# Expert layers of a transformer stack: the hidden products of a slot tile in two halves, and one dense token tile fewer per layer

## The diff under test

DENSE becomes 3 in layer 1 and 1 in layer 3, so there are 33 and 37 slot tiles. A tile's first products are made as two parts (hidden chunks 0 and 1, then the rest), each in a bank of its own that holds gate and up side by side in layer 3, with a signal for each part; the activation, the multiply and the second products follow part by part. In the second products the load of the expert's number comes ahead of the wait for the hidden values. VectorE scales the result of tile i-1 ahead of the copies for i+2. In layer 3 the multiply of the first dense item is ahead of the router's copy of the totals. Left out here are a change to a bias addition, which now splits a group of 4 tiles where the dense ones end, and the counts of the signals.

```diff
@@ -1335,7 +1335,7 @@
         s.close(16 * N_DMA * n_experts // unroll)
 
 
-DENSE = {1: 4, 3: 2}
+DENSE = {1: 3, 3: 1}
 SLOT_TILES = {k: (T - n) * TOP + E - 1 for k, n in DENSE.items()}
 MAX_TILES = max(SLOT_TILES.values())
 ROW = C + 2
@@ -1454,8 +1454,12 @@
         ps = net.ps(ctx, f"moe_ps{k}", 7)
         route_ps = w.route_ps[:, 0, :]
         xt_ps = lambda i: ps[:, i % 2, 0:P]
-        up_ps = lambda i: ps[:, 2 + i % 2, :]
-        gate_ps = lambda i: ps[:, 4 + i % 2, :]
+        halves = ((0, 2), (2, NU))
+        half_ps = lambda i, q: ps[:, 2 + 2 * q + i % 2, :]
+        wide_of = lambda q: (halves[q][1] - halves[q][0]) * P
+        gate_ps = lambda i, q: half_ps(i, q)[:, 0:wide_of(q)]
+        up_ps = lambda i, q: half_ps(i, q)[:, wide_of(q):2 * wide_of(q)] if gated else half_ps(i, q)[:, 0:wide_of(q)]
+        height = lambda q: sizes[halves[q][1] - 1]
         down_ps = lambda i: (route_ps if i % 2 else ps[:, 6, :])[:, 0:C]
         dense_bank = lambda n, j=0: ps[:, 2 * n + j if gated else n, :]
         ddown_ps = ps[:, 6, :]
@@ -1557,25 +1561,26 @@
             def up(i):
                 pe.wait_ge(xt_copied.sem, xt_copied.at(i + 1))
                 pe.wait_ge(staged.sem, staged.at(i + 1))
-                if i >= 2:
-                    pe.wait_ge(hidden_ready.sem, hidden_ready.at(i - 1))
-                for n, m in enumerate(sizes):
-                    cols = slice(n * P, n * P + P)
-                    if gated:
-                        pe.matmul(gate_ps(i)[0:m, cols], stage[:, i % 2, n * P:n * P + m], xt[:, i % 2, :], start=True, stop=True)
-                        last = pe.matmul(up_ps(i)[0:m, cols], stage[:, i % 2, hidden + n * P:hidden + n * P + m], xt[:, i % 2, :],
-                                         start=True, stop=True)
-                    else:
-                        last = pe.matmul(up_ps(i)[:, cols], stage[:, i % 2, cols], xt[:, i % 2, :], start=True, stop=True)
-                last.then_inc(up_ready.sem, 1)
+                for q, (lo, hi) in enumerate(halves):
+                    if i >= 2:
+                        pe.wait_ge(hidden_ready.sem, hidden_ready.at(2 * (i - 2) + q + 1))
+                    for n in range(lo, hi):
+                        m, cols = sizes[n], slice((n - lo) * P, (n - lo + 1) * P)
+                        if gated:
+                            pe.matmul(gate_ps(i, q)[0:m, cols], stage[:, i % 2, n * P:n * P + m], xt[:, i % 2, :], start=True, stop=True)
+                        c = int(gated) * hidden + n * P
+                        last = pe.matmul(up_ps(i, q)[0:m, cols], stage[:, i % 2, c:c + m], xt[:, i % 2, :], start=True, stop=True)
+                    last.then_inc(up_ready.sem, 1)
 
             def down(i):
-                pe.wait_ge(hidden_ready.sem, hidden_ready.at(i + 1))
                 if i >= 2:
                     pe.wait_ge(scaled.sem, scaled.at(i - 1))
                 e = pe.value_load(owner_of[0:1, i:i + 1], min_val=0, max_val=E - 1)
-                for n, m in enumerate(sizes):
-                    last = pe.matmul(down_ps(i), hid[0:m, i % 2, n, :], w.down[0:m, e, n, :], start=(n == 0), stop=(n == NU - 1))
+                for q, (lo, hi) in enumerate(halves):
+                    pe.wait_ge(hidden_ready.sem, hidden_ready.at(2 * i + q + 1))
+                    for n in range(lo, hi):
+                        m = sizes[n]
+                        last = pe.matmul(down_ps(i), hid[0:m, i % 2, n, :], w.down[0:m, e, n, :], start=(n == 0), stop=(n == NU - 1))
                 last.then_inc(down_ready.sem, 1)
 
             if gated:
@@ -1651,19 +1656,20 @@
                     ac.wait_ge(comb_t_ready.sem, comb_t_ready.at(1))
                     ac.copy(comb_t[:, :], route_ps).then_inc(comb_t_copied.sem, 1)
             for i in range(ST):
-                ac.wait_ge(up_ready.sem, up_ready.at(i + 1))
-                if gated:
-                    if i >= 2:
-                        ac.wait_ge(hidden_ready.sem, hidden_ready.at(i - 1))
-                    ac.activation(act[:, i % 2, 0:full, :].rearrange("p n s -> p (n s)"), gate_ps(i)[:, 0:full * P], ACT.Silu)
-                    ac.activation(act[0:w.rem, i % 2, full, :], gate_ps(i)[0:w.rem, full * P:NU * P], ACT.Silu).then_inc(gate_ready.sem, 1)
-                else:
-                    if i >= 2:
-                        ac.wait_ge(down_ready.sem, down_ready.at(i - 1))
-                    for n in range(NU):
-                        last = ac.activation(hid[:, i % 2, n, :], up_ps(i)[:, n * P:(n + 1) * P], ACT.Gelu,
-                                             bias=stage[:, i % 2, hidden + n:hidden + n + 1])
-                    last.then_inc(hidden_ready.sem, 1)
+                for q, (lo, hi) in enumerate(halves):
+                    ac.wait_ge(up_ready.sem, up_ready.at(2 * i + q + 1))
+                    if gated:
+                        if i >= 2:
+                            ac.wait_ge(hidden_ready.sem, hidden_ready.at(2 * (i - 2) + q + 1))
+                        ac.activation(act[0:height(q), i % 2, lo:hi, :].rearrange("p n s -> p (n s)"), gate_ps(i, q)[0:height(q), :],
+                                      ACT.Silu).then_inc(gate_ready.sem, 1)
+                    else:
+                        if i >= 2 and q == 0:
+                            ac.wait_ge(down_ready.sem, down_ready.at(i - 1))
+                        for n in range(lo, hi):
+                            last = ac.activation(hid[:, i % 2, n, :], up_ps(i, q)[:, (n - lo) * P:(n - lo + 1) * P], ACT.Gelu,
+                                                 bias=stage[:, i % 2, hidden + n:hidden + n + 1])
+                        last.then_inc(hidden_ready.sem, 1)
             wait_returned(ac)
             load_results(ac, 1)
 
@@ -1776,18 +1782,21 @@
...
             def stage_weights(i):
                 if i >= 2:
-                    ve.wait_ge(up_ready.sem, up_ready.at(i - 1))
+                    ve.wait_ge(up_ready.sem, up_ready.at(2 * (i - 1)))
                     if not gated:
-                        ve.wait_ge(hidden_ready.sem, hidden_ready.at(i - 1))
+                        ve.wait_ge(hidden_ready.sem, hidden_ready.at(2 * (i - 1)))
                 e = ve.value_load(owner_of[0:1, i:i + 1], min_val=0, max_val=E - 1)
                 ve.tensor_copy(stage[:, i % 2, :], w.up[:, e, :]).then_inc(staged.sem, 1)
 
@@ -1798,17 +1807,17 @@
                     ve.tensor_copy(token[:, i:cuts[c + 1]], xs[:, i:cuts[c + 1], TOK]).then_inc(tokens_made.sem, 1)
                 ve.wait_ge(xt_ready.sem, xt_ready.at(i + 1))
                 if i >= 2:
-                    ve.wait_ge(up_ready.sem, up_ready.at(i - 1))
+                    ve.wait_ge(up_ready.sem, up_ready.at(2 * (i - 1)))
                 ve.tensor_copy(xt[:, i % 2, :], xt_ps(i)).then_inc(xt_copied.sem, 1)
 
             def multiply(i):
-                ve.wait_ge(gate_ready.sem, gate_ready.at(i + 1))
                 if i >= 2:
                     ve.wait_ge(down_ready.sem, down_ready.at(i - 1))
-                ve.tensor_tensor(hid[:, i % 2, 0:full, :].rearrange("p n s -> p (n s)"),
-                                 act[:, i % 2, 0:full, :].rearrange("p n s -> p (n s)"), up_ps(i)[:, 0:full * P], ALU.mult)
-                ve.tensor_tensor(hid[0:w.rem, i % 2, full, :], act[0:w.rem, i % 2, full, :], up_ps(i)[0:w.rem, full * P:NU * P],
-                                 ALU.mult).then_inc(hidden_ready.sem, 1)
+                for q, (lo, hi) in enumerate(halves):
+                    m = height(q)
+                    flat = lambda ap: ap[0:m, i % 2, lo:hi, :].rearrange("p n s -> p (n s)")
+                    ve.wait_ge(gate_ready.sem, gate_ready.at(2 * i + q + 1))
+                    ve.tensor_tensor(flat(hid), flat(act), up_ps(i, q)[0:m, :], ALU.mult).then_inc(hidden_ready.sem, 1)
 
             def scale(i):
                 ve.wait_ge(down_ready.sem, down_ready.at(i + 1))
@@ -1817,13 +1826,13 @@
                 ve.tensor_scalar(res[:, i % 3, :], down_ps(i), xs[:, i, WGT:WGT + 1], None, ALU.mult).then_inc(scaled.sem, 1)
 
             choose()
+            if gated:
+                dense_multiply(0)
             copy_totals()
             weigh()
             place()
             weigh_rows()
             combine()
-            if gated:
-                dense_multiply(0)
             for s in range(len(items)):
                 if gated and s + 1 < len(items):
                     dense_multiply(s + 1)
@@ -1839,10 +1848,12 @@
             for i in range(ST):
                 if gated:
                     multiply(i)
+                if i:
+                    scale(i - 1)
                 if i + 2 < ST:
                     stage_weights(i + 2)
                     copy_xt(i + 2)
-                scale(i)
+            scale(ST - 1)
 
     def gather(ve, g):
 
```

(24 more changed lines are left out.)

## The program it belongs to

```python
# layer 1
logits = jnp.einsum('bsd,ed->bse', x, w_router)
top_logits, idx = jax.lax.top_k(logits, K)              # K = 2
router_weights = jax.nn.softmax(top_logits, axis=-1)
h = jax.nn.gelu(jnp.einsum('eud,bsd->bseu', w_up, x) + b_up[None, None], approximate=False)
y = jnp.einsum('edu,bseu->bsed', w_down, h) + b_down[None, None]
out = jnp.einsum('bskd,bsk->bsd', jnp.take_along_axis(y, idx[..., None], axis=2), router_weights)
# layer 3
def _ffn(x, gw, uw, dw):
    return jax.nn.silu(x @ gw.T) * (x @ uw.T) @ dw.T
...
probs = jax.nn.softmax(xf @ gate_w.T, axis=-1)
topw, topi = jax.lax.top_k(probs, TOP_K)                # TOP_K = 2
topw = topw / (topw.sum(-1, keepdims=True) + 1e-20)
...
return (shared + routed).reshape(B, S, H)
```

## Where the time went without the edit

| quantity | value |
|---|---|
| time before, median of 3 | 1688.77 us (1688.74 to 1693.43) |
| profiled execution: time, span | 1692.49 us, 1690.7 us |
| mean granted TensorE clock | 0.857 of full |
| busy PE / DVE / ACT / POOL | 1296.4 / 1073.6 / 782.9 / 388.4 us |
| layer 1, slot tiles, 745 to 808 us: busy PE, DVE, ACT | 60.91, 28.78, 33.32 of 63 us, granted clock 1.00 |
| layer 3, slot tiles, 1576 to 1665 us: busy PE, DVE, ACT | 78.04, 52.34, 17.96 of 89 us, granted clock 1.00 |
| slot loads L1482 | first issued at 714.3 us (layer 1), the last of layer 3 at 1543.6 us; 2.6 / 5.8 / 9.7 us to landing (min, median, max) |

### Profiler output for the unedited kernel

One profiled execution on the slowest core, in us unless ns is written; L12 is line 12 of the kernel. 1 busy time (PEld: TensorE's weight loads), 2 busy tenths in 40 slices (PEclk: granted clock), 3 DMA queues, 4 the chain that ended last, 5 costly groups with the idle time before them and its releaser, 6 DMA issues. The chain is left out here.

```text
span 1690.7 us, 49024 instructions
## 1 busy us (share of the span) xinstructions
PE 1296.4 (77%) x19728; PEld 792.5 (47%) x19728; DVE 1073.6 (64%) x3470; ACT 782.9 (46%) x1360; POOL 388.4 (23%) x611
## 2 busy tenths in 40 slices
PE   4699999554999996989339999966877946189883
PEld 2144445331444445779213444444467832158782
DVE  5588884456788865234578888742654673754564
ACT  3156666341566665435414666663653532332122
POOL 3211110123111111514351111110230011433232
PEclk9599999655899997999676999978877977669996
DMA  3322220314222202111232222114221000122002
GB/s 104 109 78 77 79 76 12 114 36 133 74 79 80 80 28 109 59 40 33 74 121 78 83 83 85 42 19 26 105 34 21 0 3 0 59 86 81 18 27 81
DMA packets 80169, 106.78 MB, mean 63 GB/s; under 512 B 28890, under 2 KB 62346, under 8 KB 78832
## 3 DMA queue, kind: packets, MB, share of 16 engines
q1 hardware_dynamic: 58507, 61.37, 11.9%
q0 software_dynamic: 17488, 40.28, 9.0%
q10 hardware_dynamic: 3989, 2.59, 0.6%
HBM read 82.00 MB, written 23.91 MB: 63 GB/s over the span
## 5 line engine op out<-in xcount | busy, mean ns | idle before, releaser
L839 DVE CUSTOM_DVE_ANT_0 biased_scores<-scores_ps,bias_strip 128x512 f32<-128x512 f32 x768 | 498.5, 688 | 129.7 <-PE scores_ps L721 105.2
L812 ACT ACTIVATE probs_t<-scores_t_ps 128x1024 f32<-128x1024 f32 x384 | 392.5, 1023 | 174.6 <-PE scores_t_ps L773 174.2
L721 PE MATMUL scores_ps<-k_split,q_split 48*128 48x512 bf16 x768 | 282.5, 418 | 71.8 <-DMA q_split<-q_scr 55.1
L729 PE MATMUL scores_t_ps<-q_split,k_split 51*128 51x512 bf16 x768 | 252.3, 397 | 0.0
L792 PE MATMUL out_t_ps<-probs_t,v_head 128*32 128x128 f32 x6144 | 243.2, 274 | 0.1
L773 PE MATMUL scores_t_ps<-bias_rows,flip 96*32 96x512 bf16 (+14 forms) x3072 | 221.1, 360 | 0.0
L792 PEld LDWEIGHTS out_t_ps<-probs_t,v_head 128*32 128x32 f32 x6144 | 177.7, 110 | 49.6 <-issue 1.2
L721 PEld LDWEIGHTS scores_ps<-k_split,q_split 48*128 48x128 bf16 x768 | 67.3, 94 | 240.3 <-DVE neg_max L839 109.9
L1505 POOL DMA_INDIRECT pairs<-slot_result,slot_token x66 | 64.8, 982 | 158.0 <-DVE slot_result L1817 158.0
L1024 POOL DMA_DIRECT2D bias_rows<-bias_parts_scr x48 | 33.1, 690 | 277.0 <-PE scores_t_ps L773 277.0
L773 PEld LDWEIGHTS scores_t_ps<-bias_rows,flip 96*32 96x32 bf16 x3072 | 46.6, 95 | 106.7 <-issue 106.7
(11 more groups left out here) (354 smaller groups left out, 2314.4 us busy)
## 6 DMA issues: line engine op xcount, KB each, us to landing
bias_strip<-bias_scr POOLq DMA_DIRECT2D x48, 448.0 KB, 3.9
bias_rows<-bias_parts_scr POOLq DMA_DIRECT2D x48, 186.0 KB, 5.1
slots<-in_slot_fill SPq DMA_DIRECT2D x2, 2275.0 KB, 13.7
q_split<-q_scr SPq DMA_DIRECT2D x93, 48.0 KB
k_split<-k_scr SPq DMA_DIRECT2D x90, 48.0 KB
q_scr<-parts SPq DMA_DIRECT2D x12, 256.0 KB, 2.2
k_scr<-parts SPq DMA_DIRECT2D x12, 256.0 KB, 2.7
paths<-in_fir SPq DMA_DIRECT2D x3, 1024.0 KB, 8.1
```

The costliest lines, as they stand in the source:

```text
L721: pe.matmul(s_ps[:, w, :], qs[u][rows, y * P:(y + 1) * P], ks[u][rows, y // TB * S:(y // TB + 1) * S], start=True, stop=True).then_inc(sco ...
L729: pe.matmul(st_ps[:, 2 * (g % 2) + w, :], ks[u][rows, y * P:(y + 1) * P], qs[u][rows, y // TB * S:(y // TB + 1) * S], start=True, stop=Fal ...
L812: ac.activation(probs[:, j % 2, kt, :, :], st_ps[:, 2 * (g % 2):2 * (g % 2) + 2, :], ACT.Exp, scale=-1.0).then_inc(probs_made.sem, 1)
L839: ve.tensor_tensor_reduce(out=biased[:, w, :], in0=s_ps[:, w, :], in1=reversed_row(strip[u], last), scale=1.0, scalar=3e38, op0=ALU.add, o ...
```

## Measured

Run time went down by 3.0%.

The changed kernel takes 1640.55 us (median of 4, 1636.85 to 1643.3) against 1691.1 us for the kernel before in the same comparison: a ratio of 0.9701, with a 95% interval of 0.9678 to 0.9725. The profiled execution took 1636.85 us, with a span of 1635.0 us.

The account below looks back on a forecast made before the run. It took TensorE to bound dense items and nearly layer 1's slot tiles, and a ring with VectorE to hold layer 3's. Its terms, written as -39.8 us together, nearly all on the path, gave 1649 us, range 1638 to 1664.

Parts of the forecast that it names:

- ring: Layer 3 slot tiles: second products, scale, next multiply, second products; taking the multiply out brings 2.62 us to 2.2, -10.3 us.
- Dense items are bound by TensorE: Dense items of both layers: time goes with token tiles, -13.9 us in layer 1 and -14.5 us in layer 3.
- Slot tiles of layer 1: Layer 1 slot tiles: 2.05 us each, already near TensorE's 1.97; 33 x 1.97 - 31 x 2.05 = +1.4 us.
- The unit of 0.22 us: Dense items: TensorE's time per unit of 128 columns, from 6.94/32 and 3.93/18; also used to size slot tiles.
- The halves: Slot tiles: making the products in halves starts the activation earlier; no size of its own given.
- The earlier first multiply: Layer 3, first dense item: moving its multiply earlier removes most of a 3.31 us wait, -3 us.
- Layer 1's end: Layer 1's first group of tiles now also waits for its results before it is normalized, +1.5 us.
- The exposed loads: Four more outgoing scatters end behind dense work that covers them in layer 1, barely in layer 3: +1 us.
- The strongest way to end slower: Scatters and loads exposed, VectorE holds slot tiles at 2.9 and 2.5 us: some 45 us back, 1694 us; slower 0.02.

## Looking back

### Why the prediction was right, and where its sizes were off

The time fell in the range of 1638 to 1664 us, 8.5 us under the forecast of 1649 and 2.6 us above its lower end. The forecast's own terms add up to -37.8 us and not to the -39.8 us written, so they give 1651. The gain was 50.5 us, and every larger miss went the same way; that the range held them is in part luck.

The outcome has two main causes. One is the pipeline of the slot tiles, and in it TensorE's path from the hidden values to the second products (the ones that turn hidden values into a result). The load of the expert's number into a register now stands ahead of the wait for those values. This edit alone, on the kernel before, took 24.9 us off the two layers (6.0 off layer 1, 18.9 off layer 3) and made the kernel faster by 1.2%. VectorE's new order alone took 15.2 us off layer 3; the two edits open the same ring and their gains overlap. The other cause is the dense work: a token tile less through all eight experts saved more than the two slot tiles that replaced it cost. With four and two dense tiles put back the two layers took 19.0 us more, 16.1 without a difference of TensorE's clock in the router. Not run are the changed kernel with the register load alone put back, and the halves alone on the kernel before.

- Dense items are bound by TensorE, so their cost goes with the token tiles. Right. An expert of layer 1 went from 6.94 to 5.26 us, one of layer 3 from 3.93 to 2.00 us; the forecast of -13.9 us and -14.5 us met -14.3 us (router's logits to the last dense result of layer 1) and -16.0 us (first shared to last dense result of layer 3). The 1.2 us taken off for short products were not needed: an item of one tile took 2.00 us, and half of the 3.93 us for two is 1.97.
- Slot tiles of layer 3 run in a ring (second products, scale, multiply of the next tile, second products) and open to TensorE's rate when the multiply leaves it. The ring was there, and the result was right (2.65 to 2.07 us a tile, 15.4 us less, forecast 10.3). But the prediction named the order on VectorE and the halves and left the register load out, though it is in the diff. With the order put back, the changed kernel kept 2.12 us; with the load ahead alone, the kernel before came to 2.12 with its ring closed; with the order alone it came to 2.20. Either edit is enough for most of layer 3; what the ring had to spare was the 0.77 us between the multiply and the second products, of which at least 0.52 were the load.
- Slot tiles of layer 1 were said to be near TensorE's need already, +1.4 us with two tiles more; they took 1.6 us less instead. The term was mis-sized twice. The unit of 0.22 us came from whole dense items; a slot tile of 9 such products takes 1.89 us, 0.21 each. And the 2.07 us of before held a register load behind the activation, with 0.25 us of idle time in front of the second products: the load ahead alone gave 1.94, and with the halves put back the changed kernel took 1.96 in place of 1.89.
- The halves were to start the activation earlier. They do: in layer 1 it begins 0.22 us before the last weight load of the first products ends (from 778.08 and 778.30 us), with one part 0.23 us after it (from 775.06 and 774.83 us). But with one part again the kernel took 1645.1 us against 1640.6: the layers show 2.6 us, nearly all in layer 1, where the activation, not a multiply, ends last.
- The earlier first multiply was put at 3 us, from a wait of VectorE. Mis-sized: put back alone, in one run, it cost 6.4 us at the first shared result and 5.7 us of the layer. The wait to read was TensorE's, 5.1 to 5.2 us for its banks; and while it stood still its granted clock fell to 0.50, at which the next products began.
- Layer 1's end, where the first group of tiles now waits for its results too, was +1.5 us forecast and +1.2 measured; layer 3's end, put at nothing, took 1.0 us more. The exposed loads were +1 us forecast: TensorE stood for 2.50 us in layer 3, then ran some 3 us at half clock, and the stage grew by 1.7 us.
- The strongest way to end slower was that VectorE would hold the tiles at 2.9 us in layer 3 and 2.5 us in layer 1. It did not come: VectorE is busy 57.7 of 74.6 us in layer 3's slot tiles. Its own exposed register load, 0.38 us a tile, has room beside TensorE's 2.1.

The gain of the changed kernel adds up, in the layers' intervals: 24.9 us from the load ahead alone, 6.3 us more with the halves, the order and the first multiply (with these three but four and two dense tiles the layers take 346.9 us, with the load alone 353.2), and 19.0 us from the dense tiles. These are differences of successive profiles, so they add up to the 50.1 us by themselves; the shares hold for this order of adding, since the edits overlap, and some 3 us of the 19.0 are the clock's. Whether still fewer dense tiles would pay was not tried; layer 3 already waits for its slot loads.

### What to carry to other kernels

Look at what an engine's own program does between a wait and the first instruction that needs it: a register load that does not depend on the wait belongs ahead of it, and idle time marked "issue" in front of a group, once per iteration, is the sign. In a ring over two engines count this latency as a link, and when an edit offers several ways to cut the ring, expect the first to take most of the gain: here either of two edits took layer 3 from 2.65 us a tile to 2.20 or less, where TensorE allows 2.07. Where one engine's wait is to be removed, size it by the wait of the engine that bounds the stage, not by the one on which the moved instruction runs.

### What the runs showed of the hardware that was not expected

From the end of a multiply on VectorE to TensorE's next weight load, with a wait and a register load between, 0.77 us passed, and 0.78 us from the end of an activation on ScalarE (kernel before). With the register load ahead of the wait it was 0.25 and 0.45 us, and no idle time stood in front of the weight load, so these two are upper bounds. TensorE's clock in the router of layer 3 differed between kernels with the same instructions there. Behind one pause of 1.50 us it stayed at 2.4 GHz in two profiles; behind pauses of 1.36 or 1.58 us and 1.50 us, with only 0.49 us of products between, it went to 1.2 GHz for some 7 us in two others, a difference of 3 us in the time. The longer standstill came from the clock itself: it had risen earlier in those two, so TensorE was done sooner and waited longer for VectorE.
